# Attention and feed-forward kernel: values and sums of two units in one slot, whole-height tiles, tail steps on even slots

**Profiler page.** One profiled execution on the slowest core, in us unless ns is written; L12 is line 12 of the kernel. 1 busy time (PEld: TensorE's weight loads), 2 busy tenths in 40 slices (PEclk: granted clock), 3 DMA queues, 4 the chain that ended last, 5 costly groups with the idle time before them and its releaser, 6 DMA issues.

```text
span 2439.5 us, 101754 instructions; the slowest of 8 cores (2422.8 to 2439.5 us)
## 1 busy us (share of the span) xinstructions
PE 1992.3 (82%) x42648; PEld 740.7 (30%) x43024; DVE 683.8 (28%) x1084; ACT 2047.6 (84%) x2289; POOL 219.5 (9%) x190
## 2 busy tenths in 40 slices
PE   5777788878888888888878888888888888888876
PEld 2222233322333232323333333333333322333332
DVE  2532221242223222223223322223223322222214
ACT  2468899988899888988989888988999888988973
POOL 2000000010001100010011100010011100010011
PEclk9889999999999999999999999999999999999998
DMA  9753311130211212121121212121121311123111
GB/s 144 133 119 84 84 46 31 42 96 26 69 43 61 74 46 65 46 91 43 37 74 43 92 46 64 39 95 48 37 74 42 92 46 62 39 87 114 37 52 37
DMA packets 89578, 158.58 MB, mean 65 GB/s; under 512 B 19888, under 2 KB 60080, under 8 KB 89136
## 3 DMA queue, kind: packets, MB, share of 16 engines
q1 hardware_dynamic: 65680, 107.12, 13.9%
q0 software_dynamic: 23456, 44.93, 8.7%
HBM read 109.88 MB, written 40.89 MB: 62 GB/s over the span
## 4 chain that ended last, share of the span: by engine, by line
ACT 39%; PE 32%; issue 16%; DVE 6%; DMA 4%; SPq 2%; ACTq 1%; POOL 0%; DVEq 0%; another core or an unknown queue 0%; POOLq 0%
ACT Psb L936 38%; PE PS L790 11%; PE PS L809 6%; PE PS L821 5%; PE PS L735 2%; SPq L454 2%; PE PS L764 2%; DMA osb<-hT 1%; DVE xs L1042 1%; DMA rbc<-rec 1%; DVE xs L1044 1%; ACTq L933 1%; DMA bf_sb<-sinT 1%; PE PS L689 1%; DVE rec L1054 1%
## 5 line engine op out<-in xcount | busy, mean ns | idle before, releaser
L936 ACT ACTIVATE Psb<-PS 128x1024 bf16<-128x1024 f32 x2048 | 1945.6, 1031 | 229.4 <-PE PS L790 218.3
L790 PE MATMUL PS<-Qsb,Ksb 64*32 64x512 bf16 x16384 | 866.0, 393 | 240.2 <-ACT Psb L936 197.1
L809 PE MATMUL PS<-Psb,Vsb 64*32 64x512 bf16 x16384 | 870.1, 385 | 29.7 <-issue 16.6
L790 PEld LDWEIGHTS PS<-Qsb,Ksb 64*32 64x32 bf16 x16384 | 265.4, 90 | 857.7 <-issue 841.7
L821 PE MATMUL PS<-Psb,ones_sb 128*32 128x256 bf16 x8192 | 422.5, 283 | 19.1 <-issue 19.1
L809 PEld LDWEIGHTS PS<-Psb,Vsb 64*32 64x32 bf16 x16384 | 279.4, 90 | 88.8 <-issue 64.8
L1077 DVE TENSOR_TENSOR X<-PS,X 128x512 f32<-128x512 f32 x112 | 77.3, 690 | 619.0 <-PE PS L768 317.7
L821 PEld LDWEIGHTS PS<-Psb,ones_sb 128*32 128x32 bf16 x8192 | 125.0, 95 | 383.5 <-issue 383.5
L1042 DVE COPY xs<-PS 128x512 f32<-128x512 f32 x64 | 44.2, 691 | 417.9 <-PE PS L821 417.9
L1059 DVE TENSOR_TENSOR osb<-xs,rbc 128x512 bf16<-128x512 f32 x64 | 44.3, 692 | 307.3 <-DMA rbc<-rec 307.3
L735 PE MATMUL PS<-wbuf,osb 128*128 128x512 bf16 x308 | 103.9, 382 | 25.4 <-issue 17.5
(11 more groups left out here) (106 smaller groups left out, 705.8 us busy)
## 6 DMA issues: line engine op xcount, KB each, us to landing
wbuf<-wo_p POOLq DMA_DIRECT2D x32, 512.0 KB, 7.4
rbc<-rec SPq DMA_DIRECT2D x512, 32.0 KB, 1.9
X<-h SPq DMA_DIRECT2D x28, 512.0 KB, 4.1
x_scr<-X SPq DMA_DIRECT2D x28, 512.0 KB, 3.3
X<-x_scr SPq DMA_DIRECT2D x28, 512.0 KB, 3.6
wbuf<-wf_p POOLq DMA_DIRECT2D x28, 512.0 KB, 7.1
out<-X SPq DMA_DIRECT2D x28, 512.0 KB, 2.9
X<-W_ffn SPq DMA_DIRECT2D x16, 512.0 KB, 4.6
```

Of the source, the lines that this page charges most:

```text
L790: m = pe.matmul(PS[32 * j:32 * (j + 1), b0 + 512 * hh:b0 + 512 * (hh + 1)], Ksb[rows, k0:k0 + 32], Qsb[rows, 512 * p:512 * (p + 1)], tile_ ...
L809: pe.matmul(PS[32 * j:32 * (j + 1), b0:b0 + 512], Vsb[rows, v0:v0 + 32], Psb[rows, p0 + 512 * (j // 2):p0 + 512 * (j // 2 + 1)], start=fir ...
L936: act.activation(Psb[:, 1024 * (g % 4):1024 * (g % 4 + 1)], PS[:, 1024 * (g % 2):1024 * (g % 2 + 1)], AF.Exp, scale=0.125).then_inc(sem["e ...
```

**Old kernel.**

| what | value |
|---|---|
| time, median of 3 | 2429.45 us (2427.1 to 2540.72) |
| the profiled execution | 2441.04 us, span of its slowest core 2439.5 us |
| TensorE matmul (PE) busy | 1992.3 us (82%), 42,648 instructions |
| TensorE weight load (PEld) busy | 740.7 us (30%), 43,024 instructions |
| ScalarE (ACT) busy | 2047.6 us (84%), 2,289 instructions |
| VectorE (DVE) busy | 683.8 us (28%) |
| granted TensorE clock, mean by core | 0.964 to 0.971 |

**Task.**

```python
# x: (8, 4096, 1024) f32; 16 heads of 64 (48 plain + 16 rotary), rank-128 latents
c_kv = x @ W_dkv + b_dkv
c_q  = x @ W_dq + b_dq
q = concat(c_q @ W_uq + b_uq, rotary(c_q @ W_qr + b_qr))
k = concat(c_kv @ W_uk + b_uk, rotary(x @ W_kr + b_kr))
v = c_kv @ W_uv + b_uv
attn = softmax(q k^T / sqrt(64))
x = layernorm(x + (attn v) @ W_o + b_o)
w = int4_quantised(W_ffn)
x = layernorm(x + x @ w + b_ffn + (x @ a) @ b)
```

**Patch.** The scores of a unit go from eight matmuls of 64x32 weights to two of 64x128. The values go from eight matmuls of 64x32 per unit, into two banks that VectorE adds up, to four of 128x32 into one bank, which alternates from pair to pair between banks 4 and 5. Values and sums of units g-3 and g-2 stand together in slot g, if it is odd; even slots hold none. The background steps stand on even slots only, 2.8 slots apart on average, where they stood 2.6 or 2.7 apart on slots of either kind. At the end of a pair VectorE copies the sums alone, takes reciprocals in four parts where there were two, and multiplies straight from the bank of the values; the copy, the addition and the buffer `xs` are gone.

```diff
-    for qt in range(LAST):
-        T = qt + 1
-        ap_t = {}
-        t = 10.0
-        for sub in range(4):
-            for i in range(8):
-                at(T, t, ("o", qt, sub, i // 4, i % 4))
-                if sub == 3 and i >= 4:
-                    at(T, t + 0.1, ("wf", qt, i % 4))
-                t += 2.6
-            e = t - 2.6
...
-        t = 116.0
-        for sub in range(4):
-            at(T, t, ("z", qt, sub))
-            t += 2.7
-            for i in range(8):
-                at(T, t, ("f", qt, sub, i // 4, i % 4))
-                if sub == 3 and i >= 4:
-                    at(T, t + 0.1, ("wo", qt, i % 4))
-                t += 2.7
-            e = t - 2.7
...
-    for qt in range(1, NQT):
-        T = qt - 1
-        at(T, 70.0, ("ql", qt))
-        at(T, 99.0, ("qr", qt, 0))
-        at(T, 101.0, ("qr", qt, 1))
-        at(T, 103.0, ("rope", qt))
-        for p in range(3):
-            at(T, 106.0 + 2.5 * p, ("qp", qt, p))
-        for p in range(3, 7):
-            at(T, 222.0 + 4 * (p - 3) + (2 if p == 6 else 0), ("qp", qt, p))
-        at(T + 1, 4.0, ("qp", qt, 7))
+    for T in range(NQT):
+        qt, nx = T - 1, T + 1
+        tail, more = T > 0, nx < NQT
+        seq = []
+        if tail:
+            seq.append((4, ("qp", T, 7)))
+            for sub in range(4):
+                for half in range(2):
+                    for i in range(4):
+                        seq.append((8, ("o", qt, sub, half, i)))
+                    if sub and half == 0:
+                        seq.append((0, ("tr", qt, sub - 1)))
+        if more:
+            for k in range(2):
+                seq.append((106, ("qr", nx, k)))
+            seq.append((112, ("qp", nx, 0)))
+            seq.append((112, ("qp", nx, 1)))
+        if tail:
+            seq.append((114, ("tr", qt, 3)))
+        if more:
+            seq.append((112, ("qp", nx, 2)))
+        if tail:
+            for sub in range(4):
+                seq.append((122, ("z", qt, sub)))
+                for i in range(8):
+                    seq.append((122, ("f", qt, sub, i // 4, i % 4)))
+        if more:
+            for p in range(3, 7):
+                seq.append((32 * p + 34, ("qp", nx, p)))
+        when = {}
+        t = 0.0
+        for lo, st in seq:
+            t = max(t, lo)
+            when[st] = 2 * int(t / 2 + 0.5)
+            at(T, when[st], st)
+            t += 2.8
+        if more:
...
...
-    values_at = {g: [] for g in range(NG + 1)}
-    for u in range(NG):
-        values_at[min(u + (3 if u % NKC == 0 and u else 2), NG)].append(u)
-
     ep_at = {}
     for P in range(NPAIR):
-        for k, off in enumerate((1, 2, 3, 3, 3 + max(1, NKC // 5))):
+        for k, off in enumerate((1, 2, 3, 4, 5, 5, 5 + max(1, NKC // 6))):
             ep_at.setdefault(min((P + 1) * NKC + off, NG), []).append((P, k))
...
                     rows = slice(64 * hh, 64 * (hh + 1))
+                    k0 = S * p + 128 * kc
+                    m = pe.matmul(PS[:, b0 + 512 * hh:b0 + 512 * (hh + 1)],
+                                  Ksb[rows, k0:k0 + 128], Qsb[rows, 512 * p:512 * (p + 1)],
+                                  tile_position=(64 * hh, 0))
+                m.then_inc(sem["s_done"], 1)
+            def values(g):
+                P, p = g // NKC, (g // NKC) % NP
+                b0 = 2048 + 512 * (P % 2)
+                first, last = g % NKC == 0, g % NKC == NKC - 2
+                if first and P >= 2:
+                    pe.wait_ge(sem["nrm_done"], P - 1)
+                for u in (g, g + 1):
+                    pe.wait_ge(sem["exp_done"], u + 1)
+                    p0 = 1024 * (u % 4)
                     for j in range(4):
-                        k0 = S * p + 128 * kc + 32 * j
-                        m = pe.matmul(PS[32 * j:32 * (j + 1), b0 + 512 * hh:b0 + 512 * (hh + 1)],
-                                      Ksb[rows, k0:k0 + 32], Qsb[rows, 512 * p:512 * (p + 1)],
-                                      tile_position=(64 * hh, 32 * j))
-                m.then_inc(sem["s_done"], 1)
-            def values(g):
-                P, p, kc = g // NKC, (g // NKC) % NP, g % NKC
-                first, last = kc == 0, kc == NKC - 1
-                p0 = 1024 * (g % 4)
-                pe.wait_ge(sem["exp_done"], g + 1)
-                for r in range(2):
-                    rows = slice(64 * r, 64 * (r + 1))
-                    b0 = 2048 + 512 * r
-                    if first and P:
-                        pe.wait_ge(sem["pv_free"], 3 * P - 2 + r)
-                    for j in range(4):
-                        v0 = 1024 * kc + 128 * p + 32 * j
-                        pe.matmul(PS[32 * j:32 * (j + 1), b0:b0 + 512], Vsb[rows, v0:v0 + 32],
-                                  Psb[rows, p0 + 512 * (j // 2):p0 + 512 * (j // 2 + 1)],
-                                  start=first, stop=last, tile_position=(64 * r, 32 * j))
-                if kc % 2 == 0:
-                    return
-                if g == 1:
+                        v0 = 1024 * (u % NKC) + 128 * p + 32 * j
+                        pe.matmul(PS[32 * j:32 * (j + 1), b0:b0 + 512], Vsb[:, v0:v0 + 32],
+                                  Psb[:, p0 + 512 * (j // 2):p0 + 512 * (j // 2 + 1)],
+                                  start=first and u == g, stop=last and u > g)
+                if g == 0:
                     pe.wait_ge(sem["init"], 3)
-                if kc == 1 and P:
-                    pe.wait_ge(sem["pv_free"], 3 * P)
-                for u in (g - 1, g):
+                if first and P:
+                    pe.wait_ge(sem["den_free"], P)
+                for u in (g, g + 1):
                     for j in range(4):
                         p0 = 1024 * (u % 4) + 256 * j
                         m = pe.matmul(PS[32 * j:32 * (j + 1), 3072:3328], ones_sb[:, :],
-                                      Psb[:, p0:p0 + 256], start=u % NKC == 0, stop=u % NKC == NKC - 1)
+                                      Psb[:, p0:p0 + 256], start=first and u == g,
+                                      stop=last and u > g)
                 m.then_inc(sem["pv_done"], 2)
             for g in range(NG):
                 scores(g)
-                for u in values_at[g]:
-                    values(u)
+                if g % 2 and g >= 3:
+                    values(g - 3)
                 for st in bg_at.get(g, ()):
                     if st[0] in ("qr", "qp"):
                         q_step(st)
                     else:
                         tail_step(st)
-            for u in values_at[NG]:
-                values(u)
+            values(NG - 2)
...
                 if k == 0:
                     dve.wait_ge(sem["pv_done"], (P + 1) * NKC)
                     if P:
-                        dve.wait_ge(sem["nrm_done"], P)
-                    dve.tensor_copy(xs[:, :], bank(4)).then_inc(sem["pv_free"], 1)
-                    dve.wait_ge(sem["pv_free"], 3 * P + 1)
-                    dve.tensor_tensor(xs[:, :], bank(5), xs[:, :], op=ALU.add
-                                      ).then_inc(sem["pv_free"], 1)
-                    if P:
                         dve.wait_ge(sem["ld_rec"], 128 * P)
-                    dve.tensor_copy(rec[:, :], PS[:, 3072:3328]).then_inc(sem["pv_free"], 1)
-                if k in (1, 2):
+                    dve.tensor_copy(rec[:, :], PS[:, 3072:3328]).then_inc(sem["den_free"], 1)
+                if 1 <= k <= 4:
                     if k == 1:
-                        dve.wait_ge(sem["pv_free"], 3 * P + 3)
-                    cols = slice(128 * (k - 1), 128 * k)
+                        dve.wait_ge(sem["den_free"], P + 1)
+                    cols = slice(64 * (k - 1), 64 * k)
                     dve.reciprocal(rec[:, cols], rec[:, cols]).then_inc(sem["rec_done"], 1)
-                if k == 4:
+                if k == 6:
                     dve.wait_ge(sem["ld_rec"], 128 * (P + 1))
                     if qt >= 2 and p == 0:
                         dve.wait_ge(sem["mm_misc"], misc_no["f", qt - 2, 3, 1, 3] + 1)
-                    dve.tensor_tensor(osb_pair(qt, p), xs[:, :], rbc[:, :], op=ALU.mult
+                    dve.tensor_tensor(osb_pair(qt, p), bank(4 + P % 2), rbc[:, :], op=ALU.mult
                                       ).then_inc(sem["nrm_done"], 1)
```

More of the change, by code:

```diff
@@ L114 @@
     "ev_ckv", "ev_cq", "ev_kr", "ev_kn", "exp_done", "ln_act", "x1b_e", "x1t_e", "fin_e", "lnr_e",
-    "rope_k", "ev_v", "rope_q", "ev_misc", "pv_free", "rec_done", "nrm_done", "ln_dve",
+    "rope_k", "ev_v", "rope_q", "ev_misc", "den_free", "rec_done", "nrm_done", "ln_dve",
     "wj_free", "wq1", "wqz", "wscl", "add_e", "bn_e", "mv_e", "x1_e", "z_e", "nb_e",
@@ L198, in build_program @@
     rbc = sbt("rbc", [128, 512], F32)
-    xs = sbt("xs", [128, 512], F32)
     zb_sb = sbt("zb_sb", [128, 128], BF16)
@@ L299, in build_program @@
-    for qt in range(1, NQT):
-        T = qt - 1
-        at(T, 70.0, ("ql", qt))
-        at(T, 99.0, ("qr", qt, 0))
```

(28 more changed lines are left out.)

**After the run.** The edit saved 6.8% of the run time.

The changed kernel takes 2263.38 us (median of 4, 2261.33 to 2266.23) where the kernel before took 2430.51 in the same runs: ratio 0.9318, 95% interval 0.9299 to 0.9336, 6.8% faster. The medians count every execution, the ratios leave out those in a slower state of the chip, here one of 2540.72 us of the kernel before. Forecast were 2294 us, 2215 to 2385.

What follows compares the result with a forecast made beforehand. ScalarE's exps were taken to set the pace, held up by TensorE's late scores; of 229 us of idle exps 135 were to go: 2429 - 135 = 2294 us, 8 in 10 between 2215 and 2385.

Steps and rivals of the forecast that it cites:

- ScalarE sets the pace and late scores hold it up: Loop over units: exps busy 1945.6 us and idle 229.4, of which 218.3 by scores from TensorE that came late.
- The order is at fault, not the amount of work: TensorE's loop order: 1.85 us between sums steps fits two exps' 1.89, but sums and background step together separate scores by 0.87.
- The mean of two slots fits, and the two score buffers hold the difference: TensorE in the loop: mean pair of slots about 1.78 us, under 1.89 for two exps; two score buffers absorb the variation.
- A pair of slots with a step takes 1.96 us; shape changes cost about 0.11 us: TensorE's new order: pair with background step 1.96 us, without 1.32; each change of tile shape some 0.11 us.
- The rival by which each unit would gain 0.22 us: Scores' two 64x128 matmuls don't run side by side: mean pair 2.22 us, kernel about 2490; slower given 0.09.
- Half of the instructions away, late code halved: TensorE loses about half its instructions, so gaps from late instructions, such as one of 3.08 us, should halve.
- VectorE's copies leave the start of a pair: At the start of a pair, VectorE's copies no longer stand in the way; no separate size given.
- The sum: 135 us of 229 to go, 95 to stay: Idle exps in the whole kernel: 135 of 229 us go, about 95 stay, giving 2294 us.
- three things that were to stay: Remaining gaps, steps that wait for VectorE, and runs of full slots: together about 95 us of idle exps.

**Why the prediction was right, and which sizes were off.**

The main cause: before, TensorE's order put background steps behind values and sums into one slot of 1.43 us, so that the exp behind it came late, and code came late besides. Now the usual fullest slot is 1.09 us at the full granted clock, and code no longer comes late on the slowest core. The idle time of the exps fell from 229 to 59 us, their work stayed at 1945, and the kernel went from 2430.5 to 2263.4 us. Counted from start to start, the exps lost 187 us less: 131 are short waits for scores, 44 long ones. The order alone doesn't bring this, nor do the larger matmuls: with the larger matmuls kept and the steps at their old places the kernel took 0.9592 of the time before, with the order kept and as many matmuls as before 0.9706, with both 0.9318.

- **ScalarE sets the pace and late scores hold it up.** Right. 170 us less idle time of the exps against 180 us of span.
- **The order is at fault, not the amount of work.** Right as far as it goes. With the changed tiles and the old places of the steps the kernel took 2338 us, 2.7% of the time before more than the whole change, with 0.4 us stalls behind odd slots of 1.63 us. Conversely, with the values put back into every slot TensorE worked 2.06 us for two slots with a step, over the 1.87 of two exps, and the kernel took 2268 us (ratio 0.9322), not to be told from the whole change. But the new places alone, in the kernel before, brought 0.9%, and with the new order kept and as many matmuls as before well over half of the gain was gone. So the column work is not at fault; the number and shape of the matmuls count beside the order.
- **The mean of two slots fits, and the two score buffers hold the difference.** This was too coarse. It compared the mean of two slots (1.78 us) with two exps (1.89; the eight exps in 7.57 us are seven distances between starts and one exp of 1.02, so one every 0.93 and 1.87 for two). The buffers hold little. In the changed kernel scores that waited started some 0.15 us after the exp that freed their buffer had ended (exp begun at 1003.65 us and 1.02 long, scores at 1004.82), and an exp that waited starts 0.54 us after its scores (1003.08 to 1003.62 in the run with the old places) or 0.60 where the scores are eight small matmuls (1005.55 to 1006.15 before). So with exps of 1.02 us, one every 0.93, a slot has about 3 x 0.93 - 1.02 - 0.15 - 0.54 = 1.08 us, and 1.02 with the small matmuls (estimates from those rows). What goes beyond makes the exp late: 1.43 us in the kernel before is 0.41 over, and three exps and the wait took 3.20 us (1002.95 to 1006.15) for 2.79; 1.63 us in the run with the old places is 0.55 over, and there they took 3.34 us (1000.28 to 1003.62). A pair of slots counts too. Of the 63 us that the changed kernel still loses behind odd slots, 57 stand in the 574 pairs whose even slot holds a step (0.10 us each; 1.94 us against 1.87), and 7 in the 448 without one, though the odd slot is 1.09 us in both. With as many matmuls as before in the new order, where the odd slot is 0.02 us longer and scores are ready some 0.05 us later, 56 us more were lost there.
- **A pair of slots with a step takes 1.96 us; shape changes cost about 0.11 us.** Right: 1.94 us. Scores to values take 0.32 us where the shape changes and took 0.22 where it didn't. The rival by which each unit would gain 0.22 us didn't come about: two 64x128 matmuls run side by side, as in a slot of scores alone, which took as little as 0.23 us in the run with the old places. The Trainium skill says in "TensorEngine Tiling (Array Packing)", Key Properties, that a change of tiling mode drains TensorE; the trace agrees for scores to values (0.32 against 0.22 us).
- **Half of the instructions away, late code halved.** The direction was right and the size was off: 55.7 us in gaps of over 0.9 us went to none on the slowest core, not to half. That it was late code fits the records: 22 of the 23 gaps ended 1.2 to 1.6 us after a packet of the instruction queue had landed. With as many instructions as before in the new order 27.9 us of gaps came back, and the kernel took 2365 us, 3.9% of the time before more than the whole change; but only 25 of the 107 us that its exps lost more stand behind such gaps, and 66 are short waits, so late code alone isn't the cause. Nor does it go by the number of instructions alone: with the steps on even slots and nothing else changed the gaps fell from 40 to 56 us to 21 to 29 on the eight cores. The Trainium skill says in "Runtime: NRT & Kernel Launch", Instruction fetch mechanics, that instructions are refilled in blocks of 16 KiB and that crossing a block is mostly hidden. The first agrees with the queue's 5.82 MB in 355 packets; the second holds for most of the 355 blocks of the kernel before, but 23 gaps of up to 5.6 us weren't hidden.
- **VectorE's copies leave the start of a pair.** Right that it counts: with one bank and one copy put back the kernel took 2294 us (ratio 0.9419), 1.0% of the time before more. Only 8 us of it stand at the start of a pair; nearly half of what the exps lost there (18 of 40 us) were long waits in which background steps waited for a busier VectorE.
- **The sum: 135 us of 229 to go, 95 to stay.** This is the mis-sized term: 170 went, 59 stayed. Of the three things that were to stay, late code is nothing; waits for VectorE (22 us) and runs of full slots (57 us in pairs with a step) did stay, counted from start to start, which also counts delays that leave no idle time in the profile.

Undone one at a time, the parts cost 3.9% (number and shape of the matmuls), 2.7 (places), 1.0 (alternating banks) and 0.0 (values in every second slot) of the time before, 7.6 together, where the whole gained 6.8; the intervals, about 0.3 to 0.5 either way, leave open whether that is more. Done alone in the kernel before, even slots brought 0.9% and the larger scores tiles nothing (ratio 1.004), since they put a shape change between scores and values in every slot. Which share of the 3.9% falls to the number of instructions as such, and which to the shape of the scores, was not separated.

**What to carry to other kernels.**

Where an in-order engine feeds a pacing engine through two buffers, add up each slot between two feeds, and each two of them, and move work from the longest to the shortest; a mean over many says nothing as long as one is over its budget, and more work in the short slots can be free. Cut tiles so that neighbours in the order have one shape, and judge a larger tile by what stands before and behind it. A part that brings little alone can be worth more with the others (the places of the steps 0.9% alone, 2.7% in the changed kernel), so undo parts of the whole as well as doing them alone.

**What the runs showed of the hardware.**

Values and sums, both in 128x32 tiles, follow each other without a price though their weights differ: in the run with values in every slot the sums begin 0.22 us after the values (1005.16 to 1005.38), the time of 512 columns. With 64x32 values the sums began 0.34 us after them (1001.51 to 1001.85 in the run with the scores alone changed). So 128x32 values make the better neighbour of the sums: the change of shape that the larger scores tiles add ahead of the values is saved behind them where sums follow.

A wait of TensorE can cost more than itself. Before, it stood for 3.08 us up to 1230.59 us, and in the stretch behind it the granted clock was 0.50, the lower level of 1.2 GHz; a scores step there took 0.40 us (1231.57 to 1231.97) instead of 0.22, and the exp was idle for 3.80 us (columns: stretch, its us, busy us and instructions by engine, PEclk, DMA share, GB/s):

```profile
1220.00:1228.00 8.00, 5.99 (x151) 2.38 (x148) 1.77 (x4) 7.91 (x11) 1.86 (x4) 1.00 0.83 248
1228.00:1231.00 3.00, 0.41 (x5) 0.10 (x4) 0.00 (x0) 0.59 (x1) 0.00 (x0) 0.96 0.55 220
1231.00:1233.40 2.40, 2.40 (x45) 0.62 (x40) 0.00 (x0) 1.01 (x2) 0.00 (x0) 0.50 0.03 7
```

The gap also fell at the end of a busy stretch of the DMA engines (share 0.83, then 0.55), and so did most: ahead of 17 of the 23 gaps over 0.9 us the DMA engines were busy for over three quarters of the 4 us before, where a stretch of 4 us in the loop has 0.17 on average. So late code and these transfers go together; that one causes the other was not tried.
